# A decoder layer in fp16 halves: steps of the self-attention moved between slots, and one VectorE operation of another form

## The edit

The projection of the row before moves from slot 6 to slot 7, the selection `selT` of the next row from slot 9 to slot 8. ScalarE's two halves of the norm are split: the centring is issued in slot 0, the scaling stays in slot 1, and VectorE's statistics move from slot 0 to slot 15 of the period before. The store of the finished row and the load of the row after the next move from slot 8 to 10, the load of the residual from slot 12 to 14. `pick` is computed by scalar_tensor_tensor with `chosen` broadcast as a tensor, in place of tensor_scalar with two per-partition operands.

```diff
--- before.py
+++ after.py
@@ -293,8 +293,8 @@
         TASK = [((h - NEXT_ROW_TASKS) % HEADS // 4, (h - NEXT_ROW_TASKS) % 4) for h in range(HEADS)]
         PE_STEPS = {
             1: [(-1, "heads2")], 2: [(1, "xnT")], 3: [(1, "lat")], 4: [(1, "srow")],
-            5: [(-1, "heads3")], 6: [(-1, "proj"), (1, "nT"), (1, "krope")], 7: [(1, "rank")],
-            8: [(1, "gate")], 9: [(0, "heads0"), (1, "selT")], 11: [(1, "value2")], 12: [(1, "value0")],
+            5: [(-1, "heads3")], 6: [(1, "nT"), (1, "krope")], 7: [(-1, "proj"), (1, "rank")],
+            8: [(1, "gate"), (1, "selT")], 9: [(0, "heads0")], 11: [(1, "value2")], 12: [(1, "value0")],
             13: [(0, "heads1"), (1, "value1")], 14: [(1, "value3")], 15: [(1, "value4")],
         }
 
@@ -492,7 +492,7 @@
                         transpose(c - 1, HEADS - 1)
                     if h and cur:
                         transpose(c, h - 1)
-                    if h == 8:
+                    if h == 10:
                         if prev:
                             s_x1.wait_ge(sp, c - 1, 1)
                             sp.dma_start(x1_dram[bass.ds(c - 1, 1)].rearrange("o p c -> p (o c)"),
@@ -501,7 +501,7 @@
 
                             s_xn.wait_ge(sp, c + 1, 2)
                             load(c + 2, xin, s_x)
-                    if h == 12 and cur:
+                    if h == 14 and cur:
 
                         s_out.wait_ge(sp, c, 0)
                         load(c, xres, s_xres)
@@ -760,14 +760,16 @@
             def copy(out, src, sig, scale=1.0):
                 act.activation(out, src, ACT.Copy, scale=scale).then_inc(sig.sem, 1)
 
-            def norm(r, par):
-
-                s_root.wait_ge(act, r, 1)
-
+            def centre(r):
+
+                s_ln.wait_ge(act, r, 5)
                 s_selT_ps.wait_ge(act, r, 0)
                 for i in range(TT):
                     act.activation(xn[:, i, :], xin[:, i, :], ACT.Identity, bias=meanvar[:, i, 0:1], scale=-1.0)\
                         .then_inc(s_xn.sem, 1)
+
+            def scale(r):
+                s_root.wait_ge(act, r, 1)
                 for i in range(TT):
                     s_xn.wait_ge(act, r, i + 1)
                     copy(xn[:, i, :], xn[:, i, :], s_xn, scale=rstd[:, i:i + 1])
@@ -897,8 +899,10 @@
                         take(r, r % 2, step)
                     if c < 0 and h in HALVED_IN:
                         upper_weights(*HALVED_IN[h])
+                    if h == 0 and nxt:
+                        centre(c + 1)
                     if h == 1 and nxt:
-                        norm(c + 1, 1 - par)
+                        scale(c + 1)
                     if h == 4 and nxt:
                         normed_latents(c + 1)
                     if h == 13 and nxt:
@@ -990,6 +994,7 @@
                 for i in range(TT):
                     dve.bn_stats(stats[:, i, :], xin[:, i, :]).then_inc(s_ln.sem, 1)
                 s_ln.wait_ge(dve, r, 2)
+                s_xn.wait_ge(dve, r - 1, 4)
 
                 dve.tensor_copy(held[:, 0:1], stats[:, 0, 0:1])
                 for i in range(TT):
@@ -1038,8 +1043,9 @@
                 dve.tensor_copy(rank[:, :], step_bank(r, "rank")[:, 0:2]).then_inc(s_rankop.sem, 1)
                 s_rankop.wait_ge(dve, r, 10)
                 for i in range(TT):
-                    dve.tensor_scalar(pick[:, i, :], iota64[:, :], rank[:, i:i + 1], chosen[:, i:i + 1],
-                                      ALU.is_equal, ALU.mult).then_inc(s_rankop.sem, 1)
+                    dve.scalar_tensor_tensor(pick[:, i, :], iota64[:, :], rank[:, i:i + 1],
+                                             chosen[:, i:i + 1].to_broadcast([P, KEEP]),
+                                             ALU.is_equal, ALU.mult).then_inc(s_rankop.sem, 1)
 
             def products(r, step, src, table, width, scale=None):
 
@@ -1193,8 +1199,10 @@
                             take(r, r % 2, step)
                     if c < 0 and h in HALVED_IN:
                         lower_weights(*HALVED_IN[h])
-                    if nxt and h == 0:
-                        statistics(c + 1)
+                    if c < 0 and h == 0:
+                        statistics(0)
+                    if c + 2 < B and h == HEADS - 1:
+                        statistics(c + 2)
                     if nxt and h == 5:
                         chosen_columns(c + 1)
                     if nxt and h == 10:
```

## What the kernel has to compute

```python
x = x + attn(layernorm(x))        # x: 16 rows (batch) x 256 tokens x 256 channels
x = x + xattn(layernorm(x), ctx)  # cross-attention, 16 heads
x = x + ffn(layernorm(x))         # quantised feed-forward

# attn, 16 heads of 96 = 32 (nope) + 64 (rope), values of 32:
nq = rms(x @ w_cq); ckv = rms(x @ w_ckv); gate = softmax(mean_T(x @ w_gate))
scores = x @ w_imp; sel = x[sort(top_k(scores, 64))]
a1 = attention(q, k1(ckv, x), v1(ckv), causal)      # base
a2 = attention(q, ks(sel), vs(sel))                 # selected tokens
a3 = attention(q, kw(x), vw(x), causal)             # window
out = concat_heads(g0 * a1 + g1 * a2 + g2 * a3) @ w_proj
```

## The kernel as it stood

| | |
|---|---|
| time, median of 3 runs (lowest to highest) | 1849.39 us (1846.99 to 1851.86) |
| the profiled execution: time, span | 1842.3 us, 1840.5 us |
| busy in the span | PE 81%, DVE 80%, ACT 74%, POOL 61% |
| busy of the 1100 us from 100 to 1200 us | PE 977.72, DVE 943.87, ACT 937.77, POOL 851.20 us |
| granted TensorE clock in that stretch | 0.97 |
| first and last centring of a row in 300 to 1200 us (11 rows, two each) | 364.8 and 1090.6 us |

### One profiled run, no edit

How to read it: one execution, slowest core, us unless ns; L and a number is a source line. 1 busy time by engine, 2 the same in 40 slices (tenths; PEclk the granted TensorE clock), 3 DMA queues, 4 the chain that set the end, 5 groups by cost and what they waited for, 6 DMA issues and landing times. The chain is left out here.

```text
span 1840.5 us, 48113 instructions
## 1 busy us (share of the span) xinstructions
PE 1484.9 (81%) x18350; PEld 1159.7 (63%) x18350; DVE 1468.6 (80%) x3487; ACT 1370.1 (74%) x3220; POOL 1117.5 (61%) x887
## 2 busy tenths in 40 slices
PE   3788889988989889989899898855889977975059
PEld 2566667666666666666666666634778866864048
DVE  4888888888888898988888988745898764689876
ACT  3788978888879889889798897844888854586443
POOL 1577777887777787878777877734666630033410
PEclk9999999999999999999999999876999987998569
DMA  5499999999999999999899999964786753355523
GB/s 180 91 184 177 201 169 190 191 178 197 176 169 197 179 181 208 179 183 194 169 191 187 171 191 173 190 132 130 148 159 156 168 122 109 119 191 200 196 84 127
DMA packets 633204, 309.93 MB, mean 168 GB/s; under 512 B 572304, under 2 KB 585616, under 8 KB 632592
## 3 DMA queue, kind: packets, MB, share of 16 engines
q1 hardware_dynamic: 632976, 306.87, 81.5%
HBM read 50.69 MB, written 33.55 MB: 46 GB/s over the span
## 5 line engine op out<-in xcount | busy, mean ns | idle before, releaser
L941 POOL TENSOR_TENSOR PH<-Pr,PH 128x896 f16<-128x896 f32 x256 | 483.0, 1887 | 93.6 <-ACT PH L761 93.5
L875 ACT ACTIVATE Pr<-ps,nmax 128x256 f32<-128x256 f32 (+2 forms) x1536 | 451.8, 398 | 62.0 <-DVE nmax L1154 61.6
L689 PE MATMUL ps<-QK 96*128 96x512 f16 (+2 forms) x2304 | 372.1, 294 | 6.8 <-ACT Pr L875 6.6
L761 ACT ACTIVATE PH<-Pr 128x896 f16<-128x896 f32 x256 | 243.3, 950 | 45.0 <-DMA PT<-PH 31.9
L925 POOL TENSOR_TENSOR rot<-rot 128x512 f32<-128x512 f32 x144 | 183.0, 1271 | 140.3 <-DVE rot L1056 140.0
L689 PEld LDWEIGHTS ps<-QK 96*128 96x128 f16 x2304 | 170.1, 99 | 94.2 <-ACT Pr L875 9.7
L722 PE MATMUL ps<-V_upper,PT 128*128 128x33 f16 x2048 | 168.9, 178 | 40.2 <-DMA PT<-PH 40.0
L722 PEld LDWEIGHTS ps<-V_upper,PT 128*128 128x128 f16 x2048 | 162.2, 97 | 55.5 <-issue 52.4
L1150 DVE TENSOR_REDUCE nmax<-ps 128x2 f32<-128x512 f32 x256 | 174.8, 683 | 21.2 <-PE ps L689 20.5
L725 PE MATMUL ps<-V_upper,PT 128*128 128x33 f16 x2048 | 168.7, 178 | 0.0
L723 PE MATMUL ps<-V_lower,PT 128*128 128x32 f16 x2048 | 168.7, 177 | 0.0
(11 more groups left out here) (320 smaller groups left out, 4935.3 us busy)
## 6 DMA issues: line engine op xcount, KB each, us to landing
QK<-st SPq DMA_DIRECT2D x256, 312.0 KB, 5.4
u_scratch<-ubuf SPq DMA_DIRECT2D x16, 768.0 KB, 3.8
ubuf<-u_scratch SPq DMA_DIRECT2D x16, 768.0 KB, 4.3
PT<-PH SPq DMA_TRANSPOSE x288, 5.0
xin<-in_x SPq DMA_DIRECT2D x16, 256.0 KB, 4.0
x_residual<-in_x SPq DMA_DIRECT2D x16, 256.0 KB, 4.0
x_scratch<-x_residual SPq DMA_DIRECT2D x16, 256.0 KB, 3.6
x<-x_scratch SPq DMA_DIRECT2D x16, 256.0 KB, 3.0
```

Of the source, the lines that this page charges most:

```text
L689: return pe.matmul(out, left, right, start=start, stop=stop, skip_group_check=True)
L761: act.activation(out, src, ACT.Copy, scale=scale).then_inc(sig.sem, 1)
L875: m = act.activation(out, src, ACT.Exp, bias=nmax[:, h % 2, c:c + 1])
L941: pool.tensor_tensor(both[:, 1, :], Pr[:, h % 2, :], both[:, 0, :], ALU.subtract)\
```

## On the chip

Slower: a run takes 1.3% more time than it did.

The changed kernel took 1870.85 us (median of 4 runs, 1867.02 to 1878.64), the kernel before 1849.74 us (4 runs). The ratio is 1.0129, with a 95% interval of 1.0102 to 1.0157. The profiled execution took 1870.48 us, with a span of 1868.7 us and a mean granted clock of 0.910; before it was 1842.3 us and 0.928. The lower half of the latents (one instruction a row, L1072 before, L1078 after) goes from 33.4 to 1114.4 us before and from 33.6 to 1144.6 us after: 72.07 and 74.07 us a row. What follows the last residual addition takes 603 us in both. The whole loss lies in the self-attention.

The account below looks back on a forecast made before the run. No single engine was full: PE, DVE and ACT, each busy 85 to 89%, hold each other up. Gains of 1.0 + 1.2 + 0.9 us a row, halved to 1.5, give 24 us over 16 rows: 1849 - 24 = 1825 us (1803 to 1852).

Parts of the forecast that it names:

- a cheaper `pick`: Slot 7: two VectorE instructions fall from 1.18 to about 0.21 us each, freeing 1.9 us a row; 1 us counted.
- the selection a slot sooner: Removes the wait of the task in slot 10 for selT_lower, 14.3 us over 12 rows, 1.2 us a row.
- the split norm: Takes about 0.9 us a row of ScalarE out of the way of xn, for which TensorE waits 1.5 us.
- the moved projection: Slot 6 to 7: shared key starts sooner, slot 7's first task inherits bank and wait, VectorE waits; counted as nothing.
- way to the other side: Projection in slot 7 ahead of the values makes VectorE wait 2 us or more a row: about 1873 us; slower 0.14.

## Afterwards

### Why the prediction was wrong

**The forecast** was 1825 us (1803 to 1852), faster, from three gains (a cheaper `pick`, the selection a slot sooner, the split norm) of 3.1 us a row in all, halved to 1.5 us. The kernel became 21 us slower, at 1870.85 us.

**The step that failed: the moved projection was counted as nothing.** The prediction saw that the shared key (the step `krope`, in slot 6) would start sooner and that the first task of slot 7 would inherit the PSUM bank of the task before it, and the wait until VectorE has read it. It did not work out how long TensorE then stands still. Before, 2.6 us of projection ran while VectorE was on its way to that bank and 2.1 us of idle time were left; after, only the shared key (1.3 us) runs there, and 2.1 + 2.6 - 1.3 = 3.4 us are left. Measured were 3.7 us in each of the 14 rows behind the first. Behind them the granted clock fell to 0.50 in 12 of the 14, and the task, the scores of slot 7 and the start of the projection ran at 1.2 GHz in most of them.

**The main cause of the loss is this idle time of TensorE and the fall of its clock behind it.** With the order of the changed kernel kept and the shared key simply computed three times, which leaves 1.1 us of idle time in place of 3.7, the kernel took 1826.72 us, 44 us less than the changed kernel, although it does 24 matmuls a row more; from the second row on its clock was 1.00 in every row. In the changed kernel the one row with a clock of 1.00 took 72.21 us and those with 0.92 and 0.93 took 76.33 and 77.06 us. The low clock lasts 5.7 us a row after and 3.1 us before; as it halves the speed, the 2.5 us more of it make some 1.3 us (an estimate) of the 2.0 us a row that were lost.

**The pieces.** The projection moved alone took 1858.14 us, 10 us more than before, and with it put back the changed kernel took 1855.5 us, 8 us more than before. The two do not add up to the loss of 21 us. What the traces show of the rest: with the projection moved alone TensorE stands still for the same 3.7 us in each row, but has only 4.0 us of low clock. In the changed kernel the clock falls a second time in six of 14 rows, behind a wait of 1.2 to 1.4 us that came with the earlier selection; with the projection put back, that wait was followed by a fall in one of 14 rows. With the projection last in slot 6, which keeps both the 3.7 us and the earlier selection, it fell behind that wait in ten of 14. So the second fall is frequent only where the long idle time and the earlier selection come together; why is not shown.

The prediction's way to the other side (1873 us) named the right move, the projection between the scores of slot 7 and the values, and its time was nearly met, but by chance. Its mechanism, VectorE waiting 2 us or more a row for projection and ranks, is not the main one: VectorE waits 16.7 us over 12 rows, 1.4 us each, for the projection, and with the clock held, the same order, and 14.0 us of such waits over 13 rows, the kernel is 21 us faster than before.

**The cheaper pick (1 us a row counted) did not come from its new form.** `pick` is a VectorE operation of 64 columns. In place of 1.18 us an instruction took 0.88 us in the changed kernel, 1.18 us with the projection put back and 0.37 us with the shared key made three times; the old form took 0.87 us when only the projection was moved. So the old and the new form took as long as each other with the projection in slot 6 (1.18 us) and in slot 7 (0.87 and 0.88 us). The length goes with what GpSimd does at that moment. In one row of the changed kernel:

```profile
704.67 1.88 POOL L945 TENSOR_TENSOR PH<-Pr,PH 128x896 f16<-128x896 f32 x1
...
704.72 1.92 DVE L1046 SCALAR_TENSOR_TENSOR pick<-iota,rank,chosen 128x64 f32<-128x64 f32 x1
...
706.51 1.15 POOL L934 TENSOR_TENSOR st<-rot,st 128x512 f16<-128x512 f32 x1
```

and in another:

```profile
781.14 0.48 DVE L1046 SCALAR_TENSOR_TENSOR pick<-iota,rank,chosen 128x64 f32<-128x64 f32 x2
...
781.75 1.88 POOL L945 TENSOR_TENSOR PH<-Pr,PH 128x896 f16<-128x896 f32 x1 [0.71 <-ACT PH L761]
```

The one of 1.92 us ends as GpSimd's instruction ends; with GpSimd idle two take 0.48 us together. The forecast took 0.21 us for it, from an operation of the same form with an operand in PSUM; this one reads both tensors from SBUF. The Trainium skill ("VectorE: DVE Perf Modes", Two Vector instructions with no wait between them) says that VectorE reads the second of two SBUF tensors, and the input of an operation in a two-port mode, through an interface shared with GpSimd. That agrees with these rows; no run here varied the place of an operand by itself.

**The earlier selection (1.2 us a row counted) gave nothing.** The wait for selT_lower went, and a wait of up to 1.4 us for VectorE to read another bank (16.2 us over 12 rows, against 14.3 us of the old one) took its place, as the banks go round in the order of the steps. Moved alone, the selection took 1848.58 us against 1848.92 us.

**The split norm (0.9 us a row counted)** did shorten the wait for the normalised input, from 1.5 to 0.65 us a row. What it is worth was not measured alone.

**What was right** is that the changed order can be faster than the kernel before, if TensorE is kept busy: 1826.72 us with the idle time filled. Whether the order itself is what makes it faster is not shown. The old order with matmuls added in two of its idle times took 1839.21 us, but these were filled in other places and by other amounts, and it still had 1.1 us of low clock a row. Rows that keep a clock of 1.00 take 71.29 and 72.80 us in the kernel before, 72.21 us in the changed one, 70.88 to 72.45 us (mean 71.8) in the filled old order and 70.96 to 72.13 us (mean 71.3) in the filled new one. That leaves about 0.5 us a row for the order at best, where 1.5 us were forecast.

**What stays open.** Why the changed kernel with its projection put back is 8 us slower than before, with less low clock, is not shown; the selection alone changed nothing, and the split norm, the statistics, the transfers and the new form of pick were not run alone. Half of the low time of the changed kernel (2.8 us a row) explains most but not all of the 3.2 us a row between the changed kernel and the one with the shared key made three times. That it is the clock, and not some other effect of the filled idle time, rests on the durations and the granted clock in the traces; no kernel here held the clock and kept the idle time. Nor is it shown why the clock stays at 1.00 behind some of these waits.

### What to carry to other kernels

When a step is moved on the tensor engine, work out what is left to run while the engine waits for its next bank: the step that moves away may have been what kept it busy, and the work behind an idle stretch takes longer once the granted clock has fallen. If the trace shows 0.50 behind a wait that comes back in every period, matmuls repeated in that wait are a cheap test of what the clock is worth. With banks handed out in turn, moving one step gives every step behind it another bank and another wait, so read who has the bank three steps earlier before counting a wait as gone.

### What the runs showed of the hardware that was not expected

- 3.7 us without work on TensorE, once a row, were followed within 3 us by a lower granted clock in 12 of 14 rows of the changed kernel (0.50, and matmuls of 0.42 us instead of 0.27 us), and by 1.00 in two. 1.1 us at the same place, with 24 matmuls more ahead of it, were followed by 1.00 in all 14 rows.
- The length of a wait alone did not decide it: behind the 2.1 us of idle time of the kernel before, the clock fell in six of 14 rows, and behind waits of 1.2 to 1.4 us of the changed kernel, some 13 us behind the long one, in six as well.
- 24 added matmuls a row made the kernel 44 us faster.
- A VectorE operation of 64 columns on SBUF operands took from 0.28 to 1.95 us in the new form and from 0.30 to 1.93 us in the old one; one took 1.92 us beside a GpSimd instruction of 1.88 us, two took 0.48 us with GpSimd idle.
